# Reordering the first norm's statistics, the masks and the norm-row transfers in a two-layer graph kernel

## The diff under test

In SyncE's list of a step, the norm rows are written, and read back, ahead of the loads and the store that stood before them: the write moves ahead of the adjacency loads, and the read ahead of the store. In VectorE's list, the statistics of the first norm of pair g+2 move from behind the masks to the head of the step, and the masks of pair g+1 move from behind the low parts of the attention output to ahead of them. The first step and the last two differ little: the statistics move in steps 1 to 29 and the masks in steps 1 to 30.

```diff
                 if more2:
                     load_x(g + 2, parity)
                     load_xT(g + 2)
+                    write_norm(g + 2)
                     load_adj(g + 2)
-                    write_norm(g + 2)
+                    read_norm(g + 2)
                 if prev:
                     store(g - 1, 1 - parity)
-                if more2:
-                    read_norm(g + 2)
...
             def step(g, parity, prev, more, more2):
                 n = g + 1
+                if prev and more2:
+
+                    norm0_stats(n + 1, parity)
                 mask_scores(g, parity, 0)
...
                 row_max(g, 1)
+                if prev and more:
+                    masks(n, 1 - parity)
                 if prev:
                     att_lo(g - 1, 0)
                     att_lo(g - 1, 1)
-                if prev and more:
-                    masks(n, 1 - parity)
-                if prev and more2:
-                    norm0_stats(n + 1, parity)
                 mask_scores(g, parity, 2)
```

## The program it belongs to

```python
h = relu(layernorm(x))
alpha = relu((h @ wq) @ (h @ wk).T) * (adj != 0)
x = x + softmax(alpha, axis=1) @ (h @ w)                 # first layer
h = relu(layernorm(x))
q, k, v = h @ Wq + bq, h @ Wk + bk, h @ Wv + bv          # 16 heads of 32
s = where(adj == 0, -inf, q @ k.T / sqrt(32))
x = x + (softmax(s) @ v) @ Wo + bo                       # second layer
```

## Where the time went without the edit

| what | before |
|---|---|
| median of 3 runs (lowest to highest) | 1503.72 us (1502.75 to 1505.39) |
| profiled execution: time / span | 1504.24 us / 1502.1 us |
| TensorE matmul busy | 1492.8 us, 99% |
| VectorE busy | 1049.1 us, 70% |
| ScalarE busy | 915.9 us, 61% |
| GpSimd busy | 194.7 us, 13% |
| chain that ended last, share of TensorE | 94% |
| granted TensorE clock | 1.0 |

### One profiled run, no edit

How to read it: one execution, slowest core, us unless ns; L and a number is a source line. 1 busy time by engine, 2 the same in 40 slices (tenths; PEclk the granted TensorE clock), 3 DMA queues, 4 the chain that set the end, 5 groups by cost and what they waited for, 6 DMA issues and landing times.

```text
span 1502.1 us, 35540 instructions
## 1 busy us (share of the span) xinstructions
PE 1492.8 (99%) x13044; PEld 1331.1 (89%) x13044; DVE 1049.1 (70%) x2224; ACT 915.9 (61%) x3149; POOL 194.7 (13%) x133
## 2 busy tenths in 40 slices
PE   9999999999999999999999999999999999999998
PEld 5889888999888998889988899988899988999887
DVE  5876677666787666767667766677776678666765
ACT  4665565565665655656656656556566566565566
POOL 0101111011111111110111111111101111111100
PEclk9999999999999999999999999999999999999999
DMA  6211121112111111211112111111111211112000
GB/s 232 68 29 53 49 56 42 42 35 49 56 42 44 33 56 49 56 42 37 40 49 56 42 42 35 56 49 56 42 38 39 49 56 42 42 35 56 22 16 29
DMA packets 65349, 73.50 MB, mean 49 GB/s; under 512 B 21168, under 2 KB 37552, under 8 KB 65328
## 3 DMA queue, kind: packets, MB, share of 16 engines
q1 hardware_dynamic: 63600, 72.95, 17.1%
q10 hardware_dynamic: 1728, 0.27, 0.1%
HBM read 56.37 MB, written 16.84 MB: 49 GB/s over the span
## 4 chain that ended last, share of the span: by engine, by line
PE 94%; DVE 2%; issue 1%; DMA 1%; ACT 1%; POOL 1%; another core or an unknown queue 0%; SPq 0%; DVEq 0%; POOLq 0%; ACTq 0%
PE banks L888 33%; PE banks L899 12%; PE banks L900 11%; PE banks L901 11%; PE banks L1049 7%; PE banks L1021 4%; PE banks L1060 4%; PE banks L948 4%; PE banks L911 2%; PE banks L1106 1%; PE banks L964 1%; PE banks L966 1%; PE banks L965 1%; DMA norm_rows<-rstd 1%; DMA norm_row<-norm_rows 0%
## 5 line engine op out<-in xcount | busy, mean ns | idle before, releaser
L457 ACT ACTIVATE probs<-probs,nmax 128x128 f32<-128x128 f32 x1024 | 397.5, 397 | 60.2 <-DVE nmax L685 60.0
L680 DVE SCALAR_TENSOR_TENSOR probs<-banks,mask_add 128x512 f32<-128x512 f32 x256 | 169.5, 683 | 166.9 <-PE banks L1060 164.2
L457 ACT ACTIVATION_READ_ACCUMULATOR probs<-probs,nmax 128x1 f32 x1024 | 200.7, 196 | 0.0
L692 DVE TENSOR_TENSOR probs<-probs,rsums 128x512 f32<-128x512 f32 x256 | 177.1, 692 | 8.7
L685 DVE TENSOR_REDUCE nmax<-probs 128x4 f32<-128x512 f32 x256 | 171.0, 678 | 1.2
L464 ACT ACTIVATE probs<-banks 128x512 f32<-128x512 f32 x256 | 144.8, 593 | 31.6 <-PE banks L1049 31.5
L899 PE MATMUL banks<-hT_hi,wq_hi 128*128 128x256 f32 x512 | 149.7, 292 | 0.0
L899 PE MATMUL banks<-hT_hi,m_hi 128*128 128x256 f32 x512 | 147.0, 287 | 0.3 <-DVE m_lo L732 0.2
L1049 PE MATMUL banks<-ident,probs 128*128 128x128 f32 x1024 | 145.3, 275 | 0.6 <-DVE probs L692 0.3
L900 PE MATMUL banks<-hT_lo,wq_hi 128*128 128x256 f32 x512 | 143.5, 280 | 0.0
L901 PE MATMUL banks<-hT_hi,wq_lo 128*128 128x256 f32 x512 | 143.4, 280 | 0.0
(11 more groups left out here) (109 smaller groups left out, 3739.5 us busy)
## 6 DMA issues: line engine op xcount, KB each, us to landing
x_in_sb<-in_x SPq DMA_DIRECT2D x32, 512.0 KB, 3.4
out_x<-xs SPq DMA_DIRECT2D x31, 512.0 KB, 3.9
xT_sb<-in_xT SPq DMA_DIRECT2D x30, 512.0 KB, 3.4
norm_row<-norm_rows SPq DMA_DIRECT2D x30, 256.0 KB, 5.0
adj_sb<-in_adj SPq DMA_DIRECT2D x32, 128.0 KB, 2.2
adjT_sb<-in_adjT SPq DMA_DIRECT2D x32, 128.0 KB, 2.3
probs<-in_L_gnn_wq SPq DMA_DIRECT2D x4, 256.0 KB, 6.0
probs<-in_L_gnn_wk SPq DMA_DIRECT2D x4, 256.0 KB, 6.8
```

What stands on the lines that cost most here:

```text
L457: last = nc.scalar.activation(probs[:, u, j], probs[:, u, j], ACT.Exp, bias=nmax[:, u, j:j + 1], accum_out=sums[:, u, j:j + 1])
L680: nc.vector.scalar_tensor_tensor(probs[:, u], banks[:, 0:HC, i * P:(i + 1) * P], SCALE, mask_b, ALU.mult, ALU.add).then_inc(score_masked, 1)
L692: nc.vector.tensor_tensor(probs[:, u], probs[:, u], rsums[:, u].rearrange("p (h a) -> p h a", a=1).to_broadcast([P, HC, P]), ALU.mult).the ...
```

## Expected

The prediction took TensorE's list to bound the kernel, with no work added and almost no wait to give back. The terms summed to 0 to -2 us, giving 1503.3 us, range 1501.2 to 1505.2 us.

## Timing with the edit

The edit cost 2.0% of the run time.

The change makes the kernel slower: 1534.14 us (1532.38 to 1536.1) against 1504.25 us for the kernel before in the same comparison, a ratio of 1.0199 with a 95% interval of 1.0187 to 1.0211. That is 30 us, one microsecond a step.

What follows compares the result with a forecast made beforehand.

Steps and rivals of the forecast that it cites:

- TensorE bounds the kernel: In every step the change touches, TensorE was taken as the limit: busy for all 45.80 us of one step.
- The two blocks fit into VectorE's gaps: Near VectorE's step start: masks of 1.77 us fit in 2.75 us idle, statistics of about 1.8 us in 5.18 us.
- The earlier norm row costs nothing and brings nothing: GpSimd, waiting 385.6 us in all for the row, centres sooner; busy only 6.20 us a step, its wait costs nothing.
- TensorE has only 2 us of idle time to give back: In the loop TensorE idles 2.27 us of 1000, 1.8 us in a single wait; the change gives 0 to -2 us.
- The strongest way to slower: x or adjacency lands late for the moved blocks, delaying masked scores: about 1509.5 us; slower by over 0.2% given 0.07.

## Looking back

### Why the prediction was wrong

The prediction was 1503.3 us, no change; the kernel took 1534.14 us.

**The main cause.** The change moves the statistics of the first norm to the head of the step. With them move the root on GpSimd and the write of the norm rows to DRAM, 512 separate elements of four bytes, from 13.5 us behind TensorE's first scores of a step to 0.4 us behind them. While such writes are under way, the signals between engines are held up in many steps: in the loop, gaps of over 2 us in the engines' semaphore updates stand only within 14 us behind these writes, in 20 of 29 steps after the change. At the old moment TensorE runs on over them; at the new one it is computing t for the next pair, ScalarE waits for its signal, and TensorE soon needs ScalarE's copy. That copy starts over 1 us behind the end of TensorE's second half of t in 18 of 29 steps, where it was 0.68 to 0.69 us in all of them. That the writes are the cause is shown. Added alone to the old kernel within a microsecond of that moment, with nobody waiting for them, they made it 1535.81 us. The same 2 KB written there as two whole rows left it at 1502.70 us. With the whole change in place but the root and the write held back to 10.0 us behind the scores the kernel took 1507.64 us, against 1502.36 us for the old one.

**TensorE bounds the kernel: right.** It still does in a good step, 45.87 us of 45.87 us busy.

**The two blocks fit into VectorE's gaps: right.** VectorE's new order alone, with the transfers in their old order, took 1501.50 us, a ratio of 0.9993 (0.9983 to 1.0002). The statistics with their small followers took 2.7 us in a step (743.59 to 746.25 us) where 1.8 us had been estimated, and still fitted.

**The earlier norm row costs nothing and brings nothing: this step failed.** The prediction followed the row to its reader, GpSimd, found slack there and stopped. It did not ask what the write does to others while it is under way, nor where in TensorE's work it would now fall. The wait for the row did fall from 385.6 to 15.4 us, for no gain.

**TensorE has only 2 us of idle time to give back, so the sum is 0 to -2 us: this bounded the gain alone.** The loss is new idle time, 17.0 us, and 11.1 us of longer busy time, by an estimate from the mean granted clock of 0.994 mostly at the lower clock behind stalls: the granted clock was 0.51 in 3.40 us just behind a stall of 2.50 us.

**The strongest way to slower was late data for the moved blocks: wrong mechanism.** In the loop VectorE waits for no transfer at either place. The one stall that the old trace showed, 1.78 us of TensorE, was counted as a single wait for VectorE and not followed. VectorE and ScalarE resumed there at 664.62 and 664.75 us, just behind the first recorded completion of the writes (664.23 us); VectorE's signal was that of a product which TensorE had ended at 660.34 us. It was the mechanism in small.

**What stays open.** How the writes hold up the signals is not shown. It is not the loops' branch: with the branch moved more than 20 us away the change still took 1533.96 us, and with the branch brought to the writes the old kernel took 1503.03 us. Nor is it shown why some steps escape, why TensorE itself stops without a wait, or why no signal was held when the writes followed the adjacency's transfers by 0.6 us. The two whole rows differ from the elements in the number of pieces, in their size and in being read from one partition; which of these counts is not told apart. The trace can also miss records of semaphores; the gaps are believed because the engines' own timelines stop and resume with them.

### What to carry to other kernels

An early result is not free: ask where in the critical engine's work its transfer will now fall, and look for engines that are released by nothing known at the moment when a transfer lands. Keep writes of single elements to DRAM away from the stretch where the critical engine depends on signals that come back within a few microseconds, or write whole rows. When an order is changed for slack, test the two halves apart: each half here was within 0.2% of no change and only together they cost 2%.

### What the runs showed of the hardware

- 512 writes of four bytes took about 10.4 us from the issue of their second half to the release of what waits for them (55.29 to 65.70 us in the first step of the kernel before), though a packet of theirs took 9 ns in the median; the recorded completions of two rows of 1 KB came within 1.5 us. The Trainium skill (DMA: Bandwidth & Descriptors, Specifications) says that a transfer under 512 B is done by reading, modifying and writing; the slow landing would agree with it, but no run here shows that it is the reason.
- During these writes the engines' signals stopped for up to 7.2 us (4.0 us in the kernel before), and SyncE's next issue and TensorE's matmuls stopped too; two rows of 1 KB at the same moment did none of that.
- Instruction loads of 16 KB that took about 1 us elsewhere took 10.0 us in the kernel after and 3.8 us in the kernel before when they began 3.5 us behind the first of these writes; one in the kernel after that began 8.8 us behind them took 5.0 us.
- VectorE's addition of epsilon to two numbers a partition took 0.94 us beside an addition on GpSimd, and 0.17 us alone. Beside it, it ended within 0.04 us behind the end of GpSimd's addition every time, in the kernel after and with VectorE's new order alone.
- With loops of one step on TensorE and ScalarE no instruction load of queue 8 began between 119.06 and 1449.4 us of the kernel after; with loops of two steps about nine began in every pass, and the kernel took 1661.32 us. Which of the two engines they served is not shown.
